# A four-layer graph network on 256 nodes: the matmuls of zeros leave the second attentions, the norms and layer 3

**Profiler page.** One profiled execution on the slowest core, in us unless ns is written; L12 is line 12 of the kernel. 1 busy time (PEld: TensorE's weight loads), 2 busy tenths in 40 slices (PEclk: granted clock), 3 DMA queues, 4 the chain that ended last, 5 costly groups with the idle time before them and its releaser, 6 DMA issues.

```text
span 469.3 us, 6358 instructions
## 1 busy us (share of the span) xinstructions
PE 442.6 (94%) x2433; PEld 373.1 (80%) x2433; DVE 324.2 (69%) x662; ACT 251.0 (53%) x379; POOL 19.2 (4%) x38
## 2 busy tenths in 40 slices
PE   6899999999999999999989999999989989989990
PEld 5788888888888888888878867887778878677670
DVE  5978797875774876757744546876788763556786
ACT  6954865656647446566474431145747571233860
POOL 1000000000000000000000001010000000120023
PEclk9999999999999999999999999999999999999995
DMA  8976668275383581752832232463553500000001
GB/s 293 312 281 225 213 208 283 96 261 195 102 268 102 166 256 61 246 213 102 246 102 67 86 95 68 135 200 107 187 180 112 179 0 2 1 1 0 1 1 67
DMA packets 25278, 67.13 MB, mean 143 GB/s; under 512 B 2144, under 2 KB 2208, under 8 KB 25248
## 3 DMA queue, kind: packets, MB, share of 16 engines
q1 hardware_dynamic: 25104, 66.71, 43.1%
q10 hardware_dynamic: 144, 0.02, 0.0%
HBM read 65.94 MB, written 0.79 MB: 142 GB/s over the span
## 4 chain that ended last, share of the span: by engine, by line
PE 81%; DVE 10%; ACT 4%; issue 2%; POOL 2%; DMA 0%; POOLq 0%; DVEq 0%; ACTq 0%
PE acc_ps L1292 23%; PE heads_ps L1264 23%; PE heads_ps L1361 11%; PE acc_ps L1316 4%; PE misc_ps L1396 3%; PE acc_ps L1264 2%; PE heads_ps L1622 2%; PE heads_ps L1415 2%; PE misc_ps L1389 2%; DVE w_lo L802 2%; PE misc_ps L1323 2%; DVE product L834 1%; DVE stats L898 1%; PE heads_ps L1396 1%; PE misc_ps L1341 1%
## 5 line engine op out<-in xcount | busy, mean ns | idle before, releaser
L802 DVE TENSOR_TENSOR w_lo<-w_raw,w_hi 128x2304 fp32r<-128x2304 f32 (+1 forms) x48 | 109.4, 2289 | 27.7 <-ACT w_hi L502 27.4
L502 ACT ACTIVATE w_hi<-w_raw 128x2304 fp32r<-128x2304 f32 (+1 forms) x48 | 91.0, 1907 | 13.4 <-PE heads_ps L1264 11.5
L1264 PE MATMUL heads_ps<-w_hi,xt_hi 128*128 128x512 f32 x216 | 63.8, 358 | 0.0
L1264 PE MATMUL heads_ps<-w_hi,xt_lo 128*128 128x512 f32 x216 | 62.0, 350 | 0.0
L1264 PE MATMUL heads_ps<-w_lo,xt_hi 128*128 128x512 f32 x216 | 61.9, 349 | 0.0
L1361 PE MATMUL heads_ps<-at,homes 128*128 128x256 f32 x256 | 57.3, 379 | 0.0
L1361 PEld LDWEIGHTS heads_ps<-at,homes 128*128 128x128 f32 x256 | 48.4, 190 | 6.9 <-ACT at L545 0.4
L834 DVE CUSTOM_DVE_ANT_0 product<-homes 128x768 bf16<-128x768 f32 (+1 forms) x52 | 43.1, 871 | 14.2 <-ACT homes L540 7.3
L871 DVE SCALAR_TENSOR_TENSOR z<-heads_ps,bias_one,z 128x256 f32<-128x256 f32 x64 | 27.9, 479 | 35.6 <-ACT z L561 35.6
L1292 PE MATMUL acc_ps<-w_hi,z_hi 128*128 128x512 f32 x216 | 47.8, 343 | 1.8 <-ACT z_hi L569 1.8
L1292 PE MATMUL acc_ps<-w_hi,z_lo 128*128 128x512 f32 x216 | 46.6, 338 | 2.4 <-DVE z_lo L878 2.4
(11 more groups left out here) (183 smaller groups left out, 602.2 us busy)
## 6 DMA issues: line engine op xcount, KB each, us to landing
w_raw<-in_L_gnn_W SPq DMA_DIRECT2D x32, 1152.0 KB, 5.8
w_raw<-in_L_gnn_W SPq DMA_DIRECT2D x16, 768.0 KB, 4.7
homes<-in_L_gnn_a_src SPq DMA_DIRECT2D x9, 384.0 KB, 5.1
homes<-in_L_gnn_a_dst SPq DMA_DIRECT2D x9, 384.0 KB, 7.4
w_raw<-in_L_gnn_W SPq DMA_DIRECT2D x6, 384.0 KB, 6.2
xb<-in_L_gnn_b SPq DMA_DIRECT2D x6, 384.0 KB, 4.9
homes<-in_L_gnn_att_src SPq DMA_DIRECT2D x4, 256.0 KB, 3.9
homes<-in_L_gnn_att_dst SPq DMA_DIRECT2D x4, 256.0 KB, 5.8
```

What stands on the lines that cost most here:

```text
L502: act.activation(w_hi[:, u % SLOTS, 0:size], w_raw[:, u % RAWS, 0:size], ACT.Copy).then_inc(split_hi, 1)
L802: dve.tensor_tensor(w_lo[:, j, 0:size], w_raw[:, u % RAWS, 0:size], w_hi[:, j, 0:size].bitcast(F32), ALU.subtract).then_inc(split_lo, 1)
L1264: ins = pe.matmul(to[:, q:q + size], x_part[:, k, tile_k], w_part[:, o + q:o + q + size], start=opens and not (shared and t == 1 and n == ...
```

**Starting point.**

- median of 3 runs: 470.71 us (469.95 to 471.04)
- profiled execution, its own time: 471.12 us
- span in its profile: 469.3 us
- PE busy: 442.6 us, 94%
- DVE busy: 324.2 us, 69%
- ACT busy: 251.0 us, 53%
- POOL busy: 19.2 us, 4%
- matmuls of zeros at L1396: 116
- mean granted TensorE clock: 0.99

**Task.**

```python
def gat_layer(x, W, a_s, a_d, b, edge_index):      # L0: 8 heads of 768; L2: 4 heads of 512
    h = (x @ W).reshape(n, H, C)
    e = leaky_relu((h * a_s).sum(-1)[src] + (h * a_d).sum(-1)[dst], 0.2)
    e = exp(e - segment_max(e, dst)[dst])
    alpha = e / (segment_sum(e, dst)[dst] + EPS)
    return segment_sum(h[src] * alpha[:, :, None], dst) + b

def L0_or_L2(x):                                   # two attentions: many heads, then one
    return gat_layer(elu(gat_layer(x, W1, ...)), W2, ...)      # W2: (H*C) x 768

def L1(x):   return segment_sum((x @ W)[row] * norm[:, None], col) + b
def L3(h):                                         # 12 heads of 64, one shared 64 x 64 W
    ft = einsum('nhd,od->nho', hv, W);  w = exp(leaky_relu(a1[src] + a2[dst]) - m[dst])
    return relu(segment_sum(w / denom[dst] * ft[src], dst) + einsum('nhd,od->nho', hv, W_res))

x = layernorm(x + L0(x)); x = layernorm(x + L1(x))
x = layernorm(x + L2(x)); x = layernorm(x + L3(x))
```

**Modification.** All calls of `keep_warm` but one are removed: 8 and 13 matmuls in each second attention (42 in all), 10 ahead of each of the norms of L0 and L2, 15 ahead of layer 3's shifts, 12 at the third turn of its loop over heads, and 2 or 4 in each of the turns after (26). That is 115 of 116; the one that is left clears a bank of `heads_ps` at the start. No other instruction changes, and no wait.

```diff
-        WARM_SCORES, WARM_SOFTMAX, WARM_NORM = 8, 13, 10
-        WARM_SHIFTS, WARM_EXPS, WARM_HEAD3 = 15, 12, 2
...
             def second_attention(a):
-                keep_warm(heads_ps[:, 0:BANK], WARM_SCORES)
                 spread_scores(a)
-                keep_warm(heads_ps[:, 0:BANK], WARM_SOFTMAX)
                 pe.wait_ge(exp_counted, a + 1)
                 turn(attn).then_inc(attn_turned, 1)
...
             second_attention(H0)
 
-            keep_warm(misc_ps[:, :], WARM_NORM)
             for s in range(T):
                 pe.wait_ge(x_ready, s + 1)
...
             ins.then_inc(count_turned, 1)
-            keep_warm(acc_ps[:, 0:BANK], WARM_NORM)
             turn_tile(0, 2)
...
-            keep_warm(misc_ps[:, :], WARM_SHIFTS)
             pe.wait_ge(dst_split, 2)
...
             for h in range(H3 + 3):
                 if h < H3:
                     spread3(h)
-                if h == 2:
-                    keep_warm(misc_ps[:, :], WARM_EXPS)
                 if h >= 3:
                     aggregate3(h - 3)
-                    if h < H3 + 2:
-                        keep_warm(misc_ps[:, :], WARM_HEAD3 if h < H3 else 2 * WARM_HEAD3)
```

**Effect.** New time over old: 1.0319, so slower.

The changed kernel takes 485.47 us (484.1 to 486.78), against 470.39 us before: 1.0319 of the time, interval 1.028 to 1.0358. It is slower by 15.1 us. The profiled execution took 484.41 us, its span is 482.6 us, and its mean granted clock 0.93.

A forecast was written before the change was run, and what follows sets the result against it. VectorE and ScalarE bound the attentions, norms and shifts, TensorE was busiest in layer 3's loop. +6 + 2.5 + 1.3 + 1.5 - 3.6 = +7.7 us, shaded to +7: 477.5 us, range 468 to 487.

The forecast's parts named there:

- That the fillers in the waits cost nothing, and their absence frees nothing: Second attentions, norms, ahead of layer 3's shifts: VectorE and ScalarE set the end, so removing matmuls of zeros frees nothing.
- About 6 us for the two second attentions: Both second attentions: half clock loses about 2.3 us on the product and 0.7 us on transposes each, 6 us together.
- The way back that had been read from the opening's matmuls: Anywhere the clock fell: about 4.5 us of dense work at half speed brings it back, losing some 2.3 us each time.
- 2.5 us for the convolution's product and layer 3's features: Gaps at the norms put the clock at risk under the convolution's product and layer 3's features, 2.5 us lost.
- the reading from the kernel's end: At the kernel's end, the granted clock begins to fall right after TensorE's last matmul, within the microsecond from 459 us.
- 1.3 us for the shifts' transposes and first spreads: Ahead of layer 3's loop: the shifts' transposes and first spreads lose 1.3 us to the lower clock.
- Loop over heads, 1.5 us lost at its start and 3.6 us given back, 0.4 us a head: Layer 3's loop: first heads lose 1.5 us; removing ScalarE's 0.42 us wait a head gives back 3.6 us over nine heads.
- The way to the other side, 467 us: Clock stays up in most gaps, or gaps too short; loop's gain and part of the loss remain; faster had chance 0.17.

**Why the prediction was wrong in size.**

The prediction said slower, by about 7 us; the kernel became 15.1 us slower (485.47 against 470.39 us). The time lies in the predicted range of 468 to 487 us, but the change is twice the predicted size. The main cause is TensorE's clock: without the matmuls of zeros (the fillers) it goes from 2.4 to 1.2 GHz in each softmax, at the norm of L2 and between the transposes of layer 3's shifts and its first spreads. The largest single piece is layer 3's loop over 12 heads, which starts at the low clock and stays there: 2.62 us a head in place of 1.99 us, 6.4 us of the 13.3 us between the two profiled spans. The medians are 1.8 us further apart than that: two of the four runs of the changed kernel were 2.4 us longer than the other two, and neither of them was traced.

- **That the fillers in the waits cost nothing, and their absence frees nothing: right.** From the spread of the scores to the transposes the first softmax took 3.55 us before and 3.48 us after, since it waits for VectorE and ScalarE either way; from the last group of spreads to the shifts' transposes it was 5.28 and 5.21 us.
- **About 6 us for the two second attentions: right.** The two traces show 3.1 and 2.1 us there, and with only those 42 matmuls taken out the kernel took 476.16 us, 5.5 us more. The clock fell during or after the spread of the scores, ahead of the attention's transposes, and came back during the product with the features, which took 8.11 us in place of 5.43 us in the first one. The way back that had been read from the opening's matmuls (220 ns each at first, 118 ns later; some 4.5 us) served well here, though it rested on durations alone: the trace has the granted clock at 1.00 in those microseconds too. The Trainium skill's page "TensorE: Matmul & The Clock Gate", in its part on the HAM clock gate, says that the throttled state is the default and that activity releases it; the trace agrees for these places, where dense work brought the granted clock from 0.50 back to 1.00.
- **2.5 us for the convolution's product and layer 3's features: right in sum.** In the changed kernel's trace all of it, 2.4 us, was at the features (24 matmuls in 4.67 us, 2.87 us before) and the transposes just ahead of them, and none at the convolution, which took 5.45 us in both traces. With only the 20 ahead of the norms taken out the kernel took 472.93 us, 2.2 us more, and there the convolution's matmuls took 7.13 us in place of 5.45 us as well, after the same wait of 2.3 us: whether such a wait lowers the clock depended on the run or on what came before it. So the reading from the kernel's end, that the clock begins to fall right after TensorE's last matmul, does not hold for every wait.
- **1.3 us for the shifts' transposes and first spreads: wrong, and small.** The three first spreads ran at half speed (1.64 us, 0.96 us before) and the transposes did not (0.61 and 0.60 us), and nothing was lost on the path to the first aggregation, which even gained 0.4 us: the 12 matmuls of zeros of the third turn no longer stand between the spread and that aggregation. Those 12 had kept TensorE past the moment at which the aggregation could have begun.
- **Loop over heads, 1.5 us lost at its start and 3.6 us given back, 0.4 us a head: the step that failed.** It took for granted that dense work brings the clock back wherever it is dense, and counted TensorE's busy time as dense. The loop, one matmul of 24x512 and eight of 128x65 a head, kept TensorE busy by the profile for all of 445 to 465 us at a granted clock of 0.50. The sum for it was -2.1 us; it was +6.4 us, and this 8.5 us is more than all of the miss of 8.1 us.
- **The way to the other side, 467 us, by which what is left keeps the clock up in most gaps: it did not come.** In the traced execution the clock stayed up in the gap at the first norm, but not in the softmaxes, at the norm of L2 and at the shifts, and the loop's gain never came, since the loop never ran at full clock.

What of that is shown: the gain exists at full clock, and the loop did not hold that clock. With only the loop's own 26 matmuls of zeros taken out, and the clock up when it began, two turns took 1.46 us each, 0.5 us less than a turn of the kernel before; then the clock fell within the loop and a turn took 2.62 us. The kernel took 474.74 us (three of its nine runs 471.8 to 472.1 us, where the fall was not traced), so the long waits ahead of the loop are not the only thing that lowers the clock. With all 53 of layer 3 out, and nothing else, the clock fell under the first spreads and the kernel took 476.58 us, 5.9 us more: the loss in the loop doesn't need the falls in the attentions and at the norms. Nor do two matmuls of zeros a turn bring the clock back: put back alone into the changed kernel they made it 494.34 us, each turn 3.58 us at 0.50. With only the 15 ahead of the shifts and the 12 at the third turn out, the kernel took 485.66 us, also with turns of 3.58 us. With two a turn a clock that was up stayed up; it came back in the last turns, where four a turn follow each aggregation and the spreads have ended, and no run tells which of the two did it.

What stays open is why the loop's work does not hold or restore the clock although TensorE is busy by the profile; no run here changed the shape of its matmuls. The profile models where a matmul ends, so its busy time does not show how densely the engine works. The parts measured alone sum to 13.6 us and the whole is 15.1 us; the intervals don't decide whether they act on each other.

**What to carry to other kernels.**

Before taking fillers out, ask of each stretch behind a wait not only how long the clock takes to come back, but whether the work there brings it back at all: a stretch with TensorE busy all the time can run at 0.50 to its end. What a group of fillers is worth there depends on the other group. Here the 26 inside the loop saved 4 us while the clock was up and cost 9 us once it was down; the 27 in two places ahead of its aggregations were worth 15 us with those 26 in place, but only 1.8 us without them. Read the granted clock by windows at the entry of the stretch, and keep or drop the fillers ahead of it and inside it together.

**What the runs showed of the hardware.**

- TensorE was busy by the profile for 5.00 us of 5.00 us in window after window at a granted clock of 0.50, with one matmul of 24x512 and eight of 128x65 a turn. The Trainium skill's page "TensorE: Matmul & The Clock Gate", in its part on the HAM clock gate, has the clock come back once TensorE has been busy for a while; in this loop it did not, for 20 us and more, and the measurement decides.
- With only the loop's own fillers out, the clock fell while TensorE was busy without a break by the profile, in the third turn of the loop (0.80 in the window at 438 to 440 us, 0.50 after it).
- The same wait of 2.34 us ahead of the convolution's 24 matmuls was followed by a clock of 1.00 in the changed kernel (5.45 us for them) and by a lower one in the kernel that is the same up to there and has the loop's fillers back (7.13 us).
- What keeps a clock up need not bring it back: with two matmuls of 128x512 a turn the loop stayed at 1.00 when it began there (1.99 us a turn) and at 0.50 when it began there (3.58 us a turn).
